# Narrow cross attention: where the heads get their value bias, when they are stored for the reshuffle, and how the output product is grouped

### What does this kernel compute?

```python
def _L0_xattn_ref(q, k, v, w_q, b_q, w_k, b_k, w_v, b_v, w_0, b_0):
    B = q.shape[0]; H, dk = (16, 8)
    def split_heads(x):
        return x.reshape(B, -1, H, dk).transpose(0, 2, 1, 3)
    qh = split_heads(q @ w_q + b_q)
    kh = split_heads(k @ w_k + b_k)
    vh = split_heads(v @ w_v + b_v)
    scores = jnp.einsum('bhsd,bhtd->bhst', qh, kh) / np.sqrt(dk)
    dists = jax.nn.softmax(scores, axis=-1)
    attn = jnp.einsum('bhst,bhtd->bhsd', dists, vh)
    attn = attn.reshape(B, -1, 128)        # heads are not transposed back
    return attn @ w_0 + b_0

x = x + _L0_attn_ref(layernorm(x), ...)                       # scan
x = x + _L0_xattn_ref(layernorm(x), ctx_1024, ctx_1024, ...)  # the stage of the change
x = x + _L0_ffn_ref(x, ...)                                   # local attention and MLP, 2 deep
x = x + _L1_attn_ref(x, ...); x = x + _L1_xattn_ref(layernorm(x), ctx_1024, ...); x = x + _L1_ffn_ref(x, ...)
```

### What does the change do?

The shuffle buffers and weights move into a class `Shuffle`, and the two weight loads are issued before the loads of the head groups. GpSimd adds the bias to a batch when its four groups are divided, and SyncE stores that batch after the loads of the next batch's last group. Of the last batch, 12 heads are biased and stored when three of its four groups are divided, and the last 4 heads when the last group is. The regrouped read is split: 14 tiles (the first seven batches) inside `narrow_heads`, the last 2 in `reshuffled_output`. There, transposes, copies, products and residual adds go in groups of 8, 4 and 4 tiles.

```diff
@@ -984,9 +984,39 @@
             context = ContextRing(Stage(nc, keys_ctx, g.sems, name + "_context"))
             narrow_queries(nc, g, d, name, qd, scale, context)
             narrow_keys(nc, g, d, name, kd, vd, dh, quads, context)
-        heads_out = so.sb("heads_out", [P, TILES, P])
-        narrow_heads(nc, g, name, quads, heads_out, dh)
-        reshuffled_output(nc, g, name, heads_out, d[name + "_w_0"], d[name + "_b_v"], dh)
+        shuffle = Shuffle(nc, so, name, d[name + "_w_0"], d[name + "_b_v"], dh)
+        narrow_heads(nc, g, name, quads, shuffle, dh)
+        reshuffled_output(nc, g, name, shuffle)
+class Shuffle:
+    def __init__(self, nc, s, name, wo, bv, dh):
+        self.memory = nc.dram_tensor(name + "_shuffle", (BATCHES, HEADS, 2, P, dh), F32, kind="Internal").ap()
+        self.dh, self.wo, self.bv = dh, wo, bv
+        self.heads_out = s.sb("heads_out", [P, TILES, P])
+        self.rows = s.sb("rows", [P, TILES, P])
+        self.wo_sb = s.sb("out_wo", [P, P])
+        self.bv_rows = s.sb("bv_rows", [P, P])
+        self.w_loaded, self.biased = s.sem("out_w_loaded"), s.sem("biased")
+        self.spread, self.gathered = s.sem("spread"), s.sem("gathered")
+        self.last_gathered, self.last_spread = s.sem("last_gathered"), s.sem("last_spread")
+    def load(self, sp):
+        sp.dma_start(self.bv_rows[:, :], self.bv.partition_broadcast(P)).then_inc(self.w_loaded, 16)
+        sp.dma_start(self.wo_sb[:, :], self.wo).then_inc(self.w_loaded, 16)
+    def store(self, sp, b, heads, done):
+        c = slice(heads.start * self.dh, heads.stop * self.dh)
+        for q in range(2):
+            sp.dma_start(self.memory[bass.ds(b, 1), heads, q].rearrange("b h p e -> p (b h) e"),
+                         self.heads_out[:, bass.ds(2 * b + q, 1), c].rearrange("p t (h e) -> p (t h) e", e=self.dh))\
+                .then_inc(done, 16)
+    def gather(self, sp, tiles, done):
+        flat = self.memory.rearrange("b h q p e -> (b h q p e)").rearrange("(t p c) -> p t c", p=P, c=P)
+        sp.dma_start(self.rows[:, tiles, :], flat[:, tiles, :]).then_inc(done, 16)
...
-def narrow_heads(nc, g, name, quads, heads_out, dh):
+def narrow_heads(nc, g, name, quads, shuffle, dh):
...
         STEPS = 2 * KT
-        out_f = heads_out[:, :, :].rearrange("p t c -> p (t c)")
+        out_f = shuffle.heads_out[:, :, :].rearrange("p t c -> p (t c)")
         block = ctx.enter_context(nc.Block())
...
@@ -1342,6 +1372,20 @@
         def _(pool):
             for i in range(2):
                 pool.memset(lows[i][:, :, :], 0.0).then_inc(lows_cleared, 1)
+            pool.wait_ge(shuffle.w_loaded, 32)
+            def add_bias(b, cols):
+                pool.tensor_tensor(shuffle.heads_out[:, 2 * b:2 * b + 2, cols], shuffle.heads_out[:, 2 * b:2 * b + 2, cols],
+                                   shuffle.bv_rows[:, cols].unsqueeze(1).to_broadcast([P, 2, cols.stop - cols.start]),
+                                   ALU.add).then_inc(shuffle.biased, 1)
+            for b in range(BATCHES - 1):
+                pool.wait_ge(mix_divided, (b + 1) * QUADS)
+                add_bias(b, slice(0, P))
+            pool.wait_ge(mix_divided, QN - 1)
+            add_bias(BATCHES - 1, slice(0, (HEADS - 4) * dh))
+            pool.wait_ge(mix_divided, QN)
+            add_bias(BATCHES - 1, slice((HEADS - 4) * dh, P))
         @block.sync
         def _(sp):
@@ -1351,8 +1395,18 @@
                 elif j == 0:
                     return
                 quads.load(sp, b, j)
+                if j == QUADS - 1 and not (isinstance(b, int) and b == 0):
+                    sp.wait_ge(shuffle.biased, b)
+                    shuffle.store(sp, b - 1, slice(0, HEADS), shuffle.spread)
+            shuffle.load(sp)
             walk(sp, stream)
+            sp.wait_ge(shuffle.biased, BATCHES)
+            shuffle.store(sp, BATCHES - 1, slice(0, HEADS - 4), shuffle.last_spread)
+            sp.wait_ge(shuffle.spread, 16 * 2 * (BATCHES - 1))
+            shuffle.gather(sp, slice(0, TILES - 2), shuffle.gathered)
+            sp.wait_ge(shuffle.biased, BATCHES + 1)
+            shuffle.store(sp, BATCHES - 1, slice(HEADS - 4, HEADS), shuffle.last_spread)
         @block.tensor
         def _(pe):
@@ -1578,59 +1632,61 @@
             divide(QN - 1, BATCHES - 1, QUADS - 1)
-def reshuffled_output(nc, g, name, heads_out, wo, bv, dh):
-    shuffle = nc.dram_tensor(name + "_shuffle", (BATCHES, HEADS, 2, P, dh), F32, kind="Internal").ap()
+def reshuffled_output(nc, g, name, shuffle):
     with ExitStack() as ctx:
         s = Stage(nc, ctx, g.sems, name + "_out")
-        rows = s.sb("rows", [P, TILES, P])
         rowsT = s.sb("rowsT", [P, TILES * P])
-        wo_sb = s.sb("wo", [P, P])
-        bv_rows = s.sb("bv_rows", [P, P])
-        biased = s.sem("biased")
-        spread, gathered, w_loaded = s.sem("spread"), s.sem("gathered"), s.sem("w_loaded")
         rows_transposed, rowsT_ready, product_done = s.sem("rows_transposed"), s.sem("rowsT_ready"), s.sem("product_done")
+        early = TILES - 2
         block = ctx.enter_context(nc.Block())
         @block.sync
         def _(sp):
-            sp.dma_start(bv_rows[:, :], bv.partition_broadcast(P)).then_inc(w_loaded, 16)
-            sp.dma_start(wo_sb[:, :], wo).then_inc(w_loaded, 16)
-            sp.wait_ge(biased, 1)
-            for b in range(BATCHES):
-                for q in range(2):
-                    sp.dma_start(shuffle[b, :, q].rearrange("h p e -> p h e"),
-                                 heads_out[:, 2 * b + q, :].rearrange("p (h e) -> p h e", e=dh)).then_inc(spread, 16)
-            sp.wait_ge(spread, 16 * TILES)
-            sp.dma_start(rows[:, :, :], shuffle.rearrange("b h q p e -> (b h q p e)").rearrange("(t p c) -> p t c", p=P, c=P))\
-                .then_inc(gathered, 16)
+            sp.wait_ge(shuffle.last_spread, 16 * 2 * 2)
+            shuffle.gather(sp, slice(early, TILES), shuffle.last_gathered)
         @block.tensor
         def _(pe):
-            pe.wait_ge(gathered, 16)
-            transpose_tokens(g, pe, rows, 0, rows_transposed)
+            def transposes(tiles):
+                for t in tiles:
+                    last = pe.transpose(g.ps[:, t * P:(t + 1) * P], shuffle.rows[:, t, :], g.ident[:, :])
+                last.then_inc(rows_transposed, 1)
+            def products(tiles):
+                for t in tiles:
+                    last = pe.matmul(g.ps[:, (TILES + t) * P:(TILES + t + 1) * P], rowsT[:, t * P:(t + 1) * P],
+                                     shuffle.wo_sb[:, :], start=True, stop=True)
+                last.then_inc(product_done, 1)
+            pe.wait_ge(shuffle.gathered, 16)
+            transposes(range(FIRST_ROWS))
+            transposes(range(FIRST_ROWS, SECOND_ROWS))
+            pe.wait_ge(shuffle.w_loaded, 32)
             pe.wait_ge(rowsT_ready, 1)
-            pe.wait_ge(w_loaded, 32)
-            for t in range(TILES):
-                last = pe.matmul(g.ps[:, (TILES + t) * P:(TILES + t + 1) * P], rowsT[:, t * P:(t + 1) * P], wo_sb[:, :],
-                                 start=True, stop=True)
-            last.then_inc(product_done, 1)
+            products(range(FIRST_ROWS))
+            pe.wait_ge(rowsT_ready, 2)
+            products(range(FIRST_ROWS, SECOND_ROWS))
+            pe.wait_ge(shuffle.last_gathered, 16)
+            transposes(range(SECOND_ROWS, TILES))
+            pe.wait_ge(rowsT_ready, 3)
+            products(range(SECOND_ROWS, TILES))
         @block.scalar
         def _(act):
-            act.wait_ge(rows_transposed, 1)
-            act.activation(rowsT[:, :], g.ps[:, 0:TILES * P], ACT.Copy).then_inc(rowsT_ready, 1)
+            for i, (t0, t1) in enumerate(((0, FIRST_ROWS), (FIRST_ROWS, SECOND_ROWS), (SECOND_ROWS, TILES))):
+                act.wait_ge(rows_transposed, i + 1)
+                act.activation(rowsT[:, t0 * P:t1 * P], g.ps[:, t0 * P:t1 * P], ACT.Copy).then_inc(rowsT_ready, 1)
         @block.vector
         def _(dve):
-            dve.wait_ge(w_loaded, 32)
-            dve.tensor_tensor(heads_out[:, :, :], heads_out[:, :, :],
-                              bv_rows[:, :].unsqueeze(1).to_broadcast([P, TILES, P]), ALU.add).then_inc(biased, 1)
-            dve.wait_ge(product_done, 1)
-            dve.tensor_tensor(g.x[:, :, :], g.x[:, :, :],
-                              g.ps[:, TILES * P:2 * TILES * P].rearrange("p (t c) -> p t c", c=P), ALU.add)
+            for i, (t0, t1) in enumerate(((0, FIRST_ROWS), (FIRST_ROWS, SECOND_ROWS), (SECOND_ROWS, TILES))):
+                dve.wait_ge(product_done, i + 1)
+                dve.tensor_tensor(g.x[:, t0:t1, :], g.x[:, t0:t1, :],
+                                  g.ps[:, (TILES + t0) * P:(TILES + t1) * P].rearrange("p (t c) -> p t c", c=P), ALU.add)
+FIRST_ROWS, SECOND_ROWS = 8, 12
 SLOTS = 8
```

### What did one profiled run look like?

The page is one execution under the profiler, slowest core; times in us unless marked ns, Lnnn a source line. Parts: engine busy times, 40 slices in busy tenths (PEclk is TensorE's granted clock), DMA queues, the critical chain, the costliest instruction groups (busy, mean ns, idle before and its releaser), DMA issues. The chain is left out here.

```text
span 3566.1 us, 64390 instructions
## 1 busy us (share of the span) xinstructions
PE 3074.4 (86%) x20932; PEld 2310.3 (65%) x20932; DVE 2387.9 (67%) x4303; ACT 1973.7 (55%) x4239; POOL 451.3 (13%) x560
## 2 busy tenths in 40 slices
PE   3459999999368868976589999999999999999995
PEld 1333333333135534543579999999989999999995
DVE  5458888888147656654367777777767767777775
ACT  3236777777247635652255655655656555555653
POOL 0230000000023313310021010110101101111100
PEclk8779999999679988898689999999999999999997
DMA  0262111121400000000100000000000000000000
GB/s 15 76 235 53 49 49 49 48 50 33 26 16 1 0 22 1 0 6 3 43 10 0 10 0 10 1 0 10 0 11 1 0 10 0 1 0 1 1 0 14
DMA packets 149005, 76.21 MB, mean 21 GB/s; under 512 B 101026, under 2 KB 139580, under 8 KB 148860
## 3 DMA queue, kind: packets, MB, share of 16 engines
q1 hardware_dynamic: 148860, 74.36, 8.2%
HBM read 52.77 MB, written 21.17 MB: 21 GB/s over the span
## 5 line engine op out<-in xcount | busy, mean ns | idle before, releaser
L892 DVE TENSOR_TENSOR L_xattn_heads_plo<-banks,L_xattn_heads_phi 128x512 fp32r<-128x512 f32 (+1 forms) x1024 | 555.1, 584 | 325.5 <-ACT L_xattn_heads_phi L829 325.4
L829 ACT ACTIVATE L_xattn_heads_phi<-banks 128x512 fp32r<-128x512 f32 (+1 forms) x1024 | 471.5, 520 | 278.2 <-PE banks L723 277.8
L905 DVE TENSOR_REDUCE L_xattn_heads_peak<-banks 128x1 f32<-128x1024 f32 (+1 forms) x512 | 482.5, 982 | 102.6 <-PE banks L705 102.6
L1498 DVE TENSOR_REDUCE L_xattn_heads_peaks<-banks 128x1 f32<-128x802 f32 x512 | 493.0, 988 | 86.6 <-PE banks L1365 82.9
L1479 ACT ACTIVATE L_xattn_heads_probsT<-banks 128x512 f32<-128x512 f32 (+1 forms) x832 | 433.7, 599 | 171.5 <-PE banks L1414 171.5
L748 PE MATMUL banks<-L_xattn_heads_phi,L_xattn_heads_khi 128*128 128x256 f32 (+1 forms) x1664 | 509.0, 306 | 0.0
L853 ACT ACTIVATE L_xattn_heads_probs<-banks,L_xattn_heads_shift 128x1024 f32<-128x1024 f32 (+1 forms) x512 | 472.9, 936 | 35.2 <-DVE L_xattn_heads_shift L913 34.4
L723 PE MATMUL banks<-ident,L_xattn_heads_probs 128*128 128x128 f32 (+1 forms) x3328 | 476.0, 275 | 2.8 <-DVE L_xattn_heads_plo L892 2.8
L750 PE MATMUL banks<-L_xattn_heads_phi,L_xattn_heads_klo 128*128 128x256 f32 (+1 forms) x1664 | 468.4, 281 | 0.0
L749 PE MATMUL banks<-L_xattn_heads_plo,L_xattn_heads_khi 128*128 128x256 f32 (+1 forms) x1664 | 467.9, 281 | 0.0
L703 PE MATMUL banks<-L_xattn_heads_chi,L_xattn_heads_qhi 128*128 128x512 f32 (+1 forms) x1024 | 366.4, 358 | 19.2 <-DVE L_xattn_heads_clo L898 11.2
(11 more groups left out here) (375 smaller groups left out, 4653.8 us busy)
## 6 DMA issues: line engine op xcount, KB each, us to landing
L_xattn_keys<-L_xattn_kv_parts SPq DMA_DIRECT2D x24, 400.2 KB, 5.4
L_xattn_kstack<-L_xattn_keys SPq DMA_DIRECT2D x64, 150.1 KB
L_xattn_values<-L_xattn_kv_values SPq DMA_DIRECT2D x8, 936.0 KB, 7.0
L_xattn_values<-L_xattn_values SPq DMA_DIRECT2D x32, 234.0 KB
L_xattn_kstack<-L_xattn_keys SPq DMA_DIRECT2D x64, 100.1 KB
L_xattn_context_raw<-in_ctx_dram SPq DMA_DIRECT2D x8, 768.0 KB
L_xattn_heads_raw<-in_ctx_dram SPq DMA_DIRECT2D x8, 768.0 KB
L_xattn_kstack<-L_xattn_keys SPq DMA_DIRECT2D x64, 50.0 KB
```

The source lines that it names most:

```text
L829: act.activation(turned_into(phi, k, q, j), turned_group(turned[j], j), ACT.Copy)\
L892: dve.tensor_tensor(turned_into(plo, k, q, j), turned_group(turned[j], j), turned_into(phi, k, q, j), ALU.subtract).then_inc(plo_ready, 1)
L905: ins = dve.tensor_reduce(peak[:, q, i:i + 1], score[:, c0:c1], AX.X, ALU.max)
L1498: dve.tensor_reduce(peaks[parity][:, 2 * q + i, c % 2:c % 2 + 1], half[c % 2][:, :, 0:WINDOW_KEYS], AX.XY, ALU.max).then_inc(chunk_taken, 1)
```

### How fast was the old version?

| what | value |
|---|---|
| measured time, median of 3 (lowest to highest) | 3566.59 us (3562.88 to 3567.06) |
| the profiled execution: its time, its span | 3567.82 us, 3566.1 us |
| TensorE busy | 3074.4 us (86%) |
| VectorE busy | 2387.9 us (67%) |
| ScalarE busy | 1973.7 us (55%) |
| GpSimd busy | 451.3 us (13%) |
| last division of the head groups starts | 918.02 us |
| first instruction of the next stage's norm starts | 975.77 us |

### Faster or slower?

Faster: a run takes 1.0% less time than it did.

The changed kernel takes 3529.29 us as the median of four executions (3522.58 to 3531.78), against 3566.52 us (3562.88 to 3567.06). The ratio is 0.9895, with a 95% interval of 0.9878 to 0.9912: faster by 37 us, with the interval at 31 to 44 us. The profiled execution is the fastest of the four, 3522.58 us.

What follows compares the result with a forecast made beforehand. TensorE was taken to bound the heads, with nothing overlapping after the last division. From 3566.6 us, 38.6 leave the path and 0.5 are added, giving 3528.5 us, with a range of 3521 to 3537.

Steps and rivals of the forecast that it cites:

- the old chain: From the last division's end to the residual add's end: weights, bias, stores, read, transposes, copy, products, add in line, 53.2 us.
- What bounds the heads: While the heads run, TensorE is the limit, 573.5 of 600 us busy, with GpSimd idle and little DMA traffic.
- The 0.5 us that the forecast set aside for the weight loads: Cost counted against the gain because the weight loads now stand ahead of the first groups of heads.
- The way to a slower kernel: Under the heads, each batch's stores delay the next group's loads 6.6 us and TensorE stands still: about 3575 us; slower 0.02.
- A pair of stores: Under the heads, seven pairs of about 2.7 us of issue each, on a queue that has room.
- The new chain: After the last division, only the last four heads and four of sixteen tiles remain: 14.6 us in place of 53.2.
- the landing of the last stores: After the last division, between the issue of two quarter-size stores and the small read: 3.9 us.
- issue and landing of the small read: After the last stores have landed: 0.8 us for the small read and about 4 for its landing.
- the other twelve tiles: In the output, TensorE does them while the last stores and the last read are under way.
- the products at the slow rate: In the output after the last read, four products were estimated at 1.6 us.
- transposes, copy and products together: After the last read: four transposes 0.9 us, copy and hand-overs 1.3, four products 1.6.

### Why was the prediction right?

**The main cause.** The output tail, from the end of the last division to the end of the residual add, is shorter: 53.2 us before, 11.0 us after, 42.2 us less. With bias and stores moved under the heads, but one late read and one output group, the tail was 22.5 us; with the early read of 14 tiles added, 16.9 us; with the three groups as well, 11.0 us. So, taken in this order, 30.7 of the 42.2 us come from the stores, the bias and the weight loads that go with it (23.4 from the stores, 6.1 from weights and bias, and 1.2 from products that ran faster afterwards), 5.6 from the early read (4.1 from an earlier start of the transposes, most of the rest from faster products) and 5.9 from the groups. Three groups without the rest gave 4.9 us. On the old chain the engines waited for the transfers: while the weights, the bias and the issue of 16 stores took 918.31 to 946.69, the compute engines did one add.

**What bounds the heads** was read rightly: TensorE, busy for 573.8 of 600 us, with room on GpSimd, SyncE and DMA. The divisions ran over 610.0 us before and after. With each batch stored three times they took 609.9 us. The 0.5 us that the forecast set aside for the weight loads cannot be seen: the first division starts anywhere from 306.8 to 313.5 us in the profiled executions.

**The way to a slower kernel**, that stores would delay the next group's loads and TensorE wait for them, does not exist here. A pair of stores held SyncE's queue for 4.3 to 6.7 us, where the forecast counted 2.7, and the heads took no longer. With two further pairs of stores in each batch, the next loads started 2.2 us later (386.76 against 384.55 us, in traces that run 0.7 us apart), the heads were no longer, and the kernel took 3525.4 us. In neither trace does TensorE wait for a load while the heads run.

**The new chain was sized too long**, 14.6 us against 11.0, and mis-sized above all in three terms. The forecast took 3.9 us for the landing of the last stores, from a row in which the last of 16 full stores was waited for; the read followed the last two small stores after 1.4 us (918.98 to 920.39). It took 4.8 us for issue and landing of the small read; the profile's list of transfers gives 2.1 us for it and 6.3 us for the read of 14 tiles (size, us from issue to landing):

```profile
L_xattn_rows<-L_xattn_shuffle SPq DMA_DIRECT2D x1, 896.0 KB, 6.3
...
L_xattn_rows<-L_xattn_shuffle SPq DMA_DIRECT2D x1, 128.0 KB, 2.1
```

The Trainium skill, "DMA: Bandwidth & Descriptors", section on the anatomy of one DMA, gives a cost per transfer of about 2.0 us plus the bytes at 436 GB/s, fitted on another issue path; for 128 KB that would be an estimate of 2.3 us, and the trace agrees with its 2.1 us. For 896 KB it would be an estimate of 4.1 us, and the trace has 6.3.

The third term was missing. The forecast let the other twelve tiles pass "while the last stores and the last read are under way". They did not fit: the read had landed at about 920.39 + 2.1 = 922.5, and the last four transposes started at 925.45, when TensorE was through with the products of the twelve. So 2.9 us of the new chain are TensorE's own. They could not begin in time either: the twelve tiles had landed by about 905.39 + 6.3 = 911.7, but TensorE took them up at 919.42, 0.4 us after SyncE had issued the last store. The kernel has this work in the block after that of the heads, which all engines leave together; that would explain the late start, but no run tried it. The terms then add up: 0.4 bias, 0.9 issue, 1.4 landing, 2.1 read, 2.9 other tiles, 0.6 transposes, 0.7 copy, 1.2 products, 0.7 add, in all 10.9, within rounding of 11.0. Against the forecast the two transfers are 5.2 us shorter, the other tiles 2.9 us longer, and transposes, copy and products together 1.3 us shorter.

**TensorE ran faster in the short tail.** The 32 matmul records of the products took 6.51 us before, 0.203 us each, and the first 24 of them 3.48 us after, 0.145 us each; the granted clock was 0.54 over the old output, after 39 us without work, and 0.80 over the new one, after 2.4 us. The pause is not the whole reason. With the old stores and only the output made in three groups, TensorE had stood still for 38.9 us too, but the clock over the output was 0.73, and the first 24 records took 3.75 us (window; length, busy us by engine, granted clock, DMA):

```profile
957.50:966.80 9.30, 8.17 (x48) 7.37 (x48) 1.86 (x3) 2.11 (x3) 0.00 (x0) 0.73 0.00 0
```

In all three the clock stood at 0.50 for a while and rose to 1.00 during the products: in the old output it was still 0.50 from 962.6 to 967.6, in the new one 1.00 from 924.1 to 928.0. What sets the moment of the rise was not tried. The Trainium skill, "TensorE: Matmul & The Clock Gate", Part 1, says that the gate follows how busy the engine has lately been and has two levels, 1.2 and 2.4 GHz; the traces agree, with values between them as means of a stretch. The forecast had counted the products at the slow rate: 1.6 us for four tiles, where it was 1.2.

**The closeness of the time is partly chance.** 3528.5 us was forecast and 3529.3 measured, but the tail gave 3.6 us more than forecast, and the measured medians show 5 us less than the tail. The difference lies within the interval of 31 to 44 us: executions of the changed kernel fall up to 9 us apart, and profiled executions of several kernels show 9 us of difference in a stage that the change does not touch (below). In later runs the kernel with the stores tripled, whose tail is the same 11.0 us, was 45 us under the kernel before that ran beside it (3525.4 against 3570.4 us).

### What carries over to other kernels?

Where a stage ends in a chain of small stores, a read and a product, count first what of it belongs to data that has long been ready: here seven of eight batches, and moving their stores under a loop that is bound by another engine was worth more than splitting reads and products together. When a tail is cut, add up each engine's own remaining work as well as the transfers: after the cut TensorE's other twelve tiles, and not the last read, decided when the last tiles began. Price a few small transfers from rows of small transfers, not from the last of 16 large ones.

### What was not expected of the hardware?

The local attention runs twice after the changed stage, and in the six profiled executions each pass took one of two lengths, 266 to 268 or 275 to 276 us. The output of the changed stage in the kernel before, and the second pass in the same execution (windows; length, busy us by engine, granted clock, DMA):

```profile
956.90:969.20 12.30, 10.19 (x48) 9.60 (x48) 0.02 (x1) 1.88 (x1) 0.00 (x0) 0.54 0.00 0
1310.40:1586.00 275.60, 226.32 (x1056) 137.89 (x1056) 165.16 (x264) 162.43 (x392) 87.55 (x48) 0.86 0.02 6
```

The second pass of the kernel before with only its output in three groups:

```profile
1305.30:1571.60 266.30, 215.59 (x1056) 128.39 (x1056) 164.80 (x264) 162.20 (x392) 87.19 (x48) 0.91 0.02 6
```

A pass is measured from its first weight load to the first load of the MLP after it, in us, in the profiled execution of each kernel:

| kernel | tail | first local pass | second local pass | granted clock in the second | after the tail, to the end |
|---|---|---|---|---|---|
| before | 53.2 | 267.2 | 275.6 | 0.86 | 2594.6 |
| changed | 11.0 | 268.3 | 266.3 | 0.91 | 2592.3 |
| stores under the heads, late read, one group | 22.5 | 275.0 | 274.9 | 0.86 | 2600.0 |
| before, with three output groups | 48.3 | 266.1 | 266.3 | 0.91 | 2587.8 |
| changed, each batch stored three times | 11.0 | 268.2 | 275.7 | 0.86 | 2595.8 |
| changed, one output group | 16.9 | 275.1 | 274.8 | 0.86 | 2603.2 |

The same 1056 matmuls take 216 us at a mean granted clock of 0.91 and 226 to 228 us at 0.86, and the pass is 9 us longer. Both lengths occur with a tail of 11.0 us, so the length of the tail does not choose between them; what does was not tried. It is 9 us per pass, about a quarter of the measured gain of 37 us, and makes single executions a poor measure here: the lengths of the tail agree to 0.01 us between the two kernels that share it, and their times do not.

The time to issue a store also differed with what had been issued just before: two stores behind a group's 15 loads took 5.15 us, or 2.6 us each, where 16 in a row took 21.85, or 1.4 us each, and four more behind a first pair 5.23, or 1.3 each. Why was not tried.
